# A segment softmax on all 128 partitions, with its penalties and masks made before the main loop

### What is the reference?

```python
alpha = jnp.einsum('ehq,qk,ehk->eh', q[dst], Wdot, k)
amax = jax.ops.segment_max(alpha, dst, num_segments=n)
ealpha = jnp.exp(alpha - amax[dst])
denom = jax.ops.segment_sum(ealpha, dst, num_segments=n)
attn = ealpha / denom[dst]
out = jax.ops.segment_sum(attn[..., None] * v, dst, num_segments=n)
```

### Which lines change?

The stretches become 16 with 8 heads each: 128 partitions of 6500 (CH = 16, CG = 13, CE = 6500), the last one padded. Early in the kernel, VectorE makes three rows of bf16 from `dst`: the penalty between neighbouring edges, and two masks, which are 0 where an edge has the destination of its stretch's first (or last) edge and -1e30 elsewhere. They are stored in DRAM as `pens`. The penalties are loaded before the main loop, the masks after it. The border work is done by two scans. In place of the second pair of scans, each mask plus the carry goes into the maximum by a pass without a dependence along the row, in four pieces; exponential and transposes back follow piece by piece, and the copies from PSUM are shared by VectorE and ScalarE.

```diff
-    CH = 10
-    CE = E // CH
-    CG = (E // GE) // CH
+    CH = 16
+    CG = -(-E // (GE * CH))
+    CE = CG * GE
+    CUT = 4
+    DP = CH * CUT
+    DE = CE // CUT
+    DF = E // DE
+    BUF = 10000
+    PIECES = [(0, 4), (4, 7), (7, 10), (10, 13)]
...
-        pen = bufP[0:CHH, 0:CE + 1]
+        al = bufA[:, 0:CE]
+        run = bufR[:, 0:CE]
+        pen = bufR[:, BUF - CE // 2 - 1:BUF].bitcast(BF16)[:, 0:CE + 1]
+        not_first = bufA[:, CE:CE + CE // 2].bitcast(BF16)
+        not_last = bufP[:, 0:CE]
...
             sp.wait_ge(s_zero, 1)
+            sp.wait_ge(s_dpair0, 1)
+            parts_of_rows = dst[0:DF * DE].rearrange("(p e) -> p e", e=DE)
+            whole_rows = dst[0:E // CE * CE].rearrange("(r e) -> r e", e=CE)
+            with nc.allow_non_contiguous_dma(reason="one value for each part of a row"):
+                sp.dma_start(dst_pair[0:DF, 1:DE + 1], parts_of_rows).then_inc(s_dpair, 16)
+                sp.dma_start(dst_pair[DF:DF + 1, 1:1 + E - DF * DE], dst[DF * DE:E].rearrange("(p e) -> p e", p=1)).then_inc(s_dpair, 16)
+                sp.dma_start(dst_pair[1:DF + 1, 0:1], parts_of_rows[:, DE - 1:DE]).then_inc(s_dpair, 16)
+                for u in range(CUT):
+                    sp.dma_start(dst_ends[u:DP - CUT:CUT, :], whole_rows[:, 0:CE:CE - 1]).then_inc(s_dpair, 16)
+                sp.dma_start(dst_ends[DP - CUT:DP, 0:1], dst[E // CE * CE:E // CE * CE + 1].partition_broadcast(CUT)).then_inc(s_dpair, 16)
...
+            sp.wait_ge(s_pen_rows, 1)
+            with nc.allow_non_contiguous_dma(reason="a single value behind the rows"):
+                sp.dma_start(pens[:, 0:DP * DE].rearrange("w (p e) -> p w e", e=DE), pen_rows).then_inc(s_pen_st, 16)
+                sp.dma_start(pens[0:1, DP * DE:DP * DE + 1], pen_rows[DP - 1:DP, 1, 0:1]).then_inc(s_pen_st, 16)
...
             sp.wait_ge(s_qst, 16)
+            sp.wait_ge(s_pen_st, 32)
+
+            def load_row(tile, w, r, n, landed):
+                sp.dma_start(tile[r * H:(r + 1) * H, 0:n], pens[w, r * CE:r * CE + n].partition_broadcast(H)).then_inc(landed, 16)
+
+            for r in range(CH):
+                load_row(pen, 0, r, CE + 1, s_pen)
             sp.wait_ge(s_goal, 1)
             load_q(0, 0)
...
-            sp.wait_ge(s_halo, 1)
             sp.wait_ge(s_alpha, SB)
-            dview = bufR[0:CHH, :].bitcast(I32)
-            for c in range(CH):
-                sp.dma_start(dview[c * H:(c + 1) * H, :], dst[c * CE:(c + 1) * CE].partition_broadcast(H)).then_inc(s_dsts, 16)
...
+            for q in range(2):
+                sp.wait_ge(s_values_st[q], 16 * IT)
+            for tile, w, landed in ((not_last, 2, s_not_last), (not_first, 1, s_not_first)):
+                for r in range(CH):
+                    load_row(tile, w, r, CE, landed)
...
+            for n, (a, b) in enumerate(PIECES):
+                act.wait_ge(s_sub, n + 1)
+                act.activation(al[:, a * GE:b * GE], al[:, a * GE:b * GE], ACT.Exp).then_inc(s_exp, 1)
+                if n >= 1:
+                    weights(*PIECES[n - 1])
+            weights(*PIECES[-1])
...
+            dve.wait_ge(s_dpair, 16 * (4 + CUT))
+            link(dve.tensor_copy(dst_ends_f[:, :], dst_ends[:, :]))
+            dve.tensor_tensor(pen_rows[:, 0, :], dst_pair[:, 1:DE + 1], dst_pair[:, 0:DE], ALU.not_equal)
+            for w in range(2):
+                link(dve.tensor_scalar(pen_rows[:, 1 + w, :], dst_pair[:, 1:DE + 1], dst_ends_f[:, w:w + 1], BIG, ALU.not_equal, ALU.mult))
+            link(dve.tensor_scalar(pen_rows[:, 0, :], pen_rows[:, 0, :], BIG, None, ALU.mult))
+            dve.sem_inc(s_pen_rows, 1)
...
-            link(dve.tensor_tensor(pen[:, 1:CE], dview[:, 1:CE], dview[:, 0:CE - 1], ALU.not_equal))
...
-            for f, b in zip(range(1, CH), range(CH - 2, -1, -1)):
...
+            dve.tensor_tensor_scan(flat(row_E[:, 0]), flat(row_pen[:, 0]), flat(last_of), BIG, ALU.add, ALU.max)
+            link(dve.tensor_tensor_scan(flat(row_E[:, 1])[:, ::-1], flat(row_pen[:, 1])[:, ::-1], flat(first_of)[:, ::-1], BIG, ALU.add, ALU.max))
...
-            link(dve.tensor_tensor_scan(run, pen[:, 0:CE], run, carry[:, 0:1], ALU.add, ALU.max))
-            link(dve.memset(pen[:, CE:CE + 1], 0.0))
-            link(dve.tensor_tensor_scan(run[:, ::-1], pen[:, CE:0:-1], run[:, ::-1], carry[:, 1:2], ALU.add, ALU.max))
-            dve.tensor_tensor(al, al, run, ALU.subtract).then_inc(s_sub, 1)
...
+            def subtract(a, b):
+                e = slice(a * GE, b * GE)
+                link(dve.scalar_tensor_tensor(out=run[:, e], in0=not_first[:, e], scalar=carry[:, 0:1], in1=run[:, e], op0=ALU.add, op1=ALU.max))
+                link(dve.scalar_tensor_tensor(out=run[:, e], in0=not_last[:, e], scalar=carry[:, 1:2], in1=run[:, e], op0=ALU.add, op1=ALU.max))
+                dve.tensor_tensor(al[:, e], al[:, e], run[:, e], ALU.subtract).then_inc(s_sub, 1)
...
+            for n, (a, b) in enumerate(PIECES):
+                subtract(a, b)
+                if n >= 2:
+                    weights(*PIECES[n - 2])
```

More of the change, by code:

```diff
@@ L67, in gnn @@
     NG = [(g, min(4, NB - g)) for g in range(0, NB, 4)]
-    assert N == NB * P and E == IT * 2 * GE and SA == SK[0] * QA and TWO % 2 == 0 and E == CH * CE and GW * WA == 4 * P
+    assert N == NB * P and E == IT * 2 * GE and SA == SK[0] * QA and TWO % 2 == 0 and CHH == 128 and CE == CUT * DE and PIECES[-1][1] == CG and GW * WA == 4 * P
     ctx = ExitStack()
@@ L82, in gnn @@
         local_dst = dram("local_dst", (SB, GE), BF16)
+        pens = dram("pens", (3, CH * CE + 8), BF16)
         v_table = dram("v_table", (NC, 128, G * W))
@@ L144, in gnn @@
         rad = sb("rad", [P, 2, G, DK + D])
-        alpha_mem = sb("alpha_em", [128, T * H])
+        alpha_mem = sb("alpha_em", [128, CH * CG * G * H])
         alpha_em = alpha_mem[0:P, :]
@@ L149, in gnn @@
         W_parts = alpha_em[0:A, 5000 + 6 * D:5000 + 6 * D + 9 * D // 2].bitcast(BF16).rearrange("a (t m f) -> a t m f", t=3, m=3)
-        bufA = sb("bufA", [128, CE])
-        bufR = sb("bufR", [128, CE])
-        bufP = sb("bufP", [128, CE + 2], BF16)
+        bufA = sb("bufA", [128, BUF])
+        bufR = sb("bufR", [128, BUF])
+        bufP = sb("bufP", [128, BUF + 2], BF16)
         adj_sb = [alpha_mem[:, 0:GW * PW // 2].bitcast(BF16).rearrange("p (w c) -> p w c", w=GW),
@@ L162, in gnn @@
         vo = v_mem[0:P, :].rearrange("p (q j f) -> p q j f", q=2, j=G)
-        keep_row, junk_row, late_row = (bufP[0:1, 4800 + 2 * SA * n:4800 + 2 * SA * (n + 1)].bitcast(F32) for n in range(3))
+        keep_row, junk_row, late_row = (bufP[0:1, 4900 + 2 * SA * n:4900 + 2 * SA * (n + 1)].bitcast(F32) for n in range(3))
         q_now = bufP[:, 9600:9600 + 2 * QP * DK].rearrange("p (k c) -> p k c", k=2)
-        al = bufA[0:CHH, :]
-        run = bufR[0:CHH, :]
-        pen = bufP[0:CHH, 0:CE + 1]
-        dst_s = sb("dst_s", [CHH, 1], I32)
+        al = bufA[:, 0:CE]
[3 more added lines that the diff above has]
+        not_last = bufP[:, 0:CE]
+        dst_pair = bufR[0:DP, 7850:7850 + DE + 1].bitcast(I32)
+        dst_ends = sb("dst_ends", [DP, 2], I32)
+        dst_ends_f = sb("dst_ends_f", [DP, 2])
+        pen_rows = bufP[0:DP, 0:3 * DE].rearrange("p (w e) -> p w e", w=3)
         tmp = bufA[0:P, 0:NB * D]
@@ L187, in gnn @@
         xT = bufR[:, 5500:6500].rearrange("p (q e) -> p q e", q=2)
-        relaid = bufR[0:P, 0:T * H]
+        relaid = bufR[0:P, 0:CH * CG * G * H].rearrange("p (k j r h) -> p k j r h", k=CG, j=G, r=CH)
         gs = bufA[0:P, 0:4 * G * W].rearrange("p (s j w) -> p s j w", s=4, j=G)
@@ L194, in gnn @@
         q_parts = bufR[0:P, 0:NB * QP * DK // 2].bitcast(BF16).rearrange("p (b t k) -> p b t k", b=NB, t=QP)
-        dl_rows = bufR[0:QB, 8000:8000 + SK[1] * GE // 2].bitcast(BF16).rearrange("s (k j p) -> s k j p", k=SK[1], j=G)
+        dl_rows = bufR[0:QB, N:N + SK[1] * GE // 2].bitcast(BF16).rearrange("s (k j p) -> s k j p", k=SK[1], j=G)
         acc = bufP[0:P, 0:2 * NB * W].bitcast(F32).rearrange("p (b w) -> p b w", b=NB)
@@ L198, in gnn @@
         carry = sb("carry", [CHH, 2])
-        row_end = sb("row_end", [1, 4, CHH])
+        row_end = sb("row_end", [1, 4, H, CH])
+        row_pen = sb("row_pen", [1, 2, H, CH])
+        row_E = sb("row_E", [1, 2, H, CH])
         row_c = sb("row_c", [1, 2, CHH])
-        row_E = sb("row_E", [1, 2, CHH])
         st25 = sb("st25", [P, 4, NB])
@@ L243, in gnn @@
         s_afree = sem("s_afree")
-        s_relaid, s_halo, s_dsts, s_alT, s_alc = (sem(n) for n in ("s_relaid", "s_halo", "s_dsts", "s_alT", "s_alc"))
+        s_dpair0, s_dpair, s_pen_rows, s_pen_st, s_pen, s_not_first, s_not_last = (sem(n) for n in ("s_dpair0", "s_dpair", "s_pen_rows", "s_pen_st", "s_pen", "s_not_first", "s_not_last"))
+        s_relaid, s_alT, s_alc, s_ala = (sem(n) for n in ("s_relaid", "s_alT", "s_alc", "s_ala"))
         s_endsd, s_endT, s_carT, s_rowE = (sem(n) for n in ("s_endsd", "s_endT", "s_carT", "s_rowE"))
```

(109 more changed lines are left out.)

### What does the profiler show before the change?

How to read it: one execution, slowest core, us unless ns; L and a number is a source line. 1 busy time by engine, 2 the same in 40 slices (tenths; PEclk the granted TensorE clock), 3 DMA queues, 4 the chain that set the end, 5 groups by cost and what they waited for, 6 DMA issues and landing times.

```text
span 3499.0 us, 75076 instructions
## 1 busy us (share of the span) xinstructions
PE 2426.2 (69%) x15875; PEld 1967.3 (56%) x15875; DVE 2415.6 (69%) x6713; ACT 1048.2 (30%) x2088; POOL 1353.4 (39%) x1058
## 2 busy tenths in 40 slices
PE   2477777777777777777777778764007777598995
PEld 1366666666666666666666677663006666344442
DVE  4787777777777777777777777764397999602103
ACT  1244444444444444444444444431000000101100
POOL 4443444444443434444444455520006999100000
PEclk7587878778778787877778888875557999798997
DMA  3233333333333333333333344431205666243330
GB/s 73 45 89 90 89 90 89 90 91 89 92 88 91 88 90 89 90 89 90 91 88 91 95 101 102 103 94 36 33 0 144 185 185 185 88 157 147 157 147 29
DMA packets 545340, 341.26 MB, mean 98 GB/s; under 512 B 435312, under 2 KB 475700, under 8 KB 542901
## 3 DMA queue, kind: packets, MB, share of 16 engines
q1 hardware_dynamic: 460100, 255.23, 27.7%
q0 software_dynamic: 69056, 54.09, 7.0%
q10 hardware_dynamic: 16128, 31.20, 3.3%
HBM read 234.72 MB, written 104.59 MB: 97 GB/s over the span
## 4 chain that ended last, share of the span: by engine, by line
SPq 45%; issue 19%; PE 19%; DVE 11%; DVEq 2%; another core or an unknown queue 2%; POOL 1%; ACT 1%; DMA 1%; POOLq 0%; ACTq 0%
SPq L359 12%; PE bank L929 9%; SPq L360 8%; PE bank L891 5%; SPq L379 5%; SPq L380 5%; SPq L353 3%; SPq L347 3%; SPq L354 2%; SPq L385 2%; SPq L350 2%; DVE bufP L1307 2%; DVEq L1310 1%; PE bank L819 1%
## 5 line engine op out<-in xcount | busy, mean ns | idle before, releaser
L532 POOL DMA_INDIRECT xg<-in_x_dram,idx_slot x800 | 976.6, 1221 | 1261.9 <-ACT idx_slot L573 1078.7
L819 PE MATMUL bank<-bufP,bufR 125*125 125x64 bf16 x2688 | 238.6, 246 | 407.4 <-ACT bufR L581 289.6
L800 PE MATMUL bank<-W2c,bufA 128*125 128x192 f32 x1600 | 507.2, 407 | 0.1
L819 PEld LDWEIGHTS bank<-bufP,bufR 125*125 125x125 bf16 x2688 | 213.2, 165 | 457.7 <-ACT bufR L581 187.0
L551 POOL TENSOR_TENSOR bufA<-bufR,alpha_em 125x544 f32<-125x544 f32 x224 | 335.1, 1533 | 338.4 <-issue 336.2
L1144 DVE TENSOR_SCALAR bufR<-iota_pair,pairA 125x250 bf16<-125x250 f16 x1424 | 461.3, 326 | 0.0
L1143 DVE TENSOR_SCALAR bufR<-iota_p,loA 125x125 bf16<-125x125 bf16 x1424 | 439.1, 312 | 0.0
L802 PE MATMUL bank<-Wlv,bufA 128*125 128x128 f32 x1600 | 420.5, 351 | 0.0
L614 ACT CAST bufR<-bufR 125x500 bf16<-125x500 f32 x356 | 215.7, 606 | 593.9 <-DMA adj<-bufR 589.1
L800 PEld LDWEIGHTS bank<-W2c,bufA 128*125 128x125 f32 x1600 | 345.7, 251 | 54.9 <-issue 33.9
L810 PE MATMUL bank<-bufR 125*125 125x250 bf16 x1424 | 267.5, 319 | 150.2 <-DVE bufR L1154 114.8
(11 more groups left out here) (230 smaller groups left out, 3804.6 us busy)
## 6 DMA issues: line engine op xcount, KB each, us to landing
v_table<-bufP SPq DMA_DIRECT2D x200, 272.0 KB, 3.4
adj<-bufR SPq DMA_DIRECT2D x714, 62.5 KB
bufR<-v_table ACTq DMA_DIRECT2D x112, 272.0 KB, 3.0
bufR<-v_table SPq DMA_DIRECT2D x112, 272.0 KB, 3.0
alpha_em<-adj SPq DMA_DIRECT2D x9, 3125.0 KB, 9.8
bufA<-adj SPq DMA_DIRECT2D x9, 3125.0 KB, 9.9
bufR<-local_dst SPq DMA_DIRECT2D x224, 125.0 KB, 3.2
xg<-in_x_dram,idx_slot POOLq DMA_INDIRECT x800
```

What stands on the lines that cost most here:

```text
L532: pool.indirect_dma_start(xg[:, q * G + j, :], None, x, bass.IndirectOffsetOnAxis(ap=idx_slot[:, q, j:j + 1], axis=0)).then_inc(s_x_rows[q ...
L800: pe.matmul(pair_bank(j // 2)[:, j % 2, 0:DK + D], lhsT=hidT[:, q, e], rhs=W2c[:, :], start=True, stop=True)
L819: mm = pe.matmul(bank[0][0:P, j * DK:(j + 1) * DK], lhsT=ohT[:, k, j * P:(j + 1) * P], rhs=q_now[0:P, k, t * DK:(t + 1) * DK], start=(t == ...
```

### What were the times without the change?

| | before |
|---|---|
| time, median of 3 | 3501.91 us |
| profiled execution | 3500.96 us, span 3499.0 us |
| PE busy | 2426.2 us (69%) |
| DVE (VectorE) busy | 2415.6 us (69%) |
| ACT (ScalarE) busy | 1048.2 us (30%) |
| POOL (GpSimd) busy | 1353.4 us (39%) |
| chain that ended last | SPq 45%, issue 19%, PE 19%, DVE 11% |

### Did it help?

The edit saved 3.1% of the run time.

The kernel after takes 3392.44 us (median; 3390.81 to 3395.34) beside 3503.01 us for the kernel before in the same comparison: a ratio of 0.9694, 95% interval 0.9682 to 0.9706. It is 110.6 us faster. The forecast was 3380 us, with 3355 to 3405 us as its range.

A forecast was written before the change was run, and what follows sets the result against it. The prediction took the stage behind the main loop as one 228 us chain without overlap, and the loop as having no spare capacity. 3502 - 139 + 18 = 3381 us; it predicted 3380 us, between 3355 and 3405 us.

The forecast's parts named there:

- the stage would shrink by 139 us: Softmax stage behind the main loop: a 228 us chain without overlap would end near 2512 us, saving 139 us.
- masks all loaded 58 us after the stage's start: Start of the stage: 3.3 MB of masks begin loading and are in near 2481 us by the old rate.
- the 10 us forecast: Before the carry passes: the carries are ready near 2471 us, so about 10 us of waiting for masks remain.
- two first scans in 27 us: In the stage: the two scans at 6500 of 10000 elements take 27 us.
- the carry exchange in 4 us: After the first scans: some 4 us, because two scans stand in for 54 small instructions.
- the passes and the subtraction in 21.5 us: After the carries: two multi-operand passes and a subtraction take 21.5 us, replacing scans of 42 us and a 10.6 us subtraction.
- a tail of 8 us: End of the stage: exponentials and transposes back run in pieces behind the passes, leaving a tail of about 8 us.
- the old return: End of the stage before the change: 27 us of return, counted beside an 8.5 us exponential.
- The price at the start: Before the main loop: preparation costs 18 us in the end, since the loop has no spare capacity to catch up.
- The penalty loads: SyncE's queue ahead of the first q load: sixteen loads, 1.66 MB, take 28 us, of which 18 us remain.
- VectorE's new work: Early in the kernel, near 25 us: it hides behind GpSimd's gathers.
- The other side: Broadcast loads at a quarter rate: masks take 230 us, the start loses 100 us, about 3600 us; slower given 0.02.

### Why was the prediction right?

The change made the kernel 110.6 us faster. The main cause is a softmax stage behind the main loop that runs alone on the chip and went from 228.6 to 88.0 us; 34.5 us were given back ahead of it, and 2.2 us gained behind it. The softmax stage means here everything from the reordering of the logits to the weights copied back.

The 140.6 us of the stage have three parts, each measured with a kernel that has only some of the change:

| kernel | stage | starts later than before by | time |
|---|---|---|---|
| before | 228.6 us | | 3501 to 3503 us |
| 128 partitions of 6500, short carry exchange, return in pieces | 162.8 us | -0.9 us | 3436.55 us |
| and penalties made before the main loop | 96.3 us | 34.7 us | 3401.93 us |
| and mask passes instead of the second scans (the change) | 88.0 us | 34.5 us | 3392.44 us |

- *The layout, with the short carry exchange and the return in pieces.* 65.8 us of the stage and, as it costs nothing elsewhere, 64.6 us of the time. A scan takes 21.0 us for rows of 10000 and 13.7 us for rows of 6500, and there were four: 29.2 us. From the last scan to the end of the stage it is 18.4 us instead of 38.3, since the rows are shorter, 13 groups of transposes stand where 20 stood, and the exponential and the return run beside the subtraction. The rest is in the reordering, the making of the penalties and the carry exchange.
- *The preparation ahead.* 66.5 us of the stage, which are the 57.5 us in which VectorE waited for dst and some 9 us of penalty making. But its price is some 35 us earlier in the kernel, so its net worth by the medians is 34.6 us (3436.55 to 3401.93 us).
- *The mask passes.* 8.3 us in the stage. They take two multi-operand instructions of 2.3 us for 2000 elements, and all of them with their subtractions take 25.4 us, not much less than the 27.7 us of two scans alone. What they bring is that they can be cut, so that exponential and transposes begin after the first piece: behind the last subtraction come 8.7 us, where 18.4 us came behind the last scan. 4.3 us of waiting for the masks stand against it.

**The stage was forecast rightly, from the rows of the kernel before.** The forecast said that the stage would shrink by 139 us, to about 89 us; it shrank by 140.6 us. Its terms: masks all loaded 58 us after the stage's start by the old transfer rate (53.7 us measured, 4.3 us of waiting instead of the 10 us forecast); two first scans in 27 us (27.5 measured); the carry exchange in 4 us (5.2 measured, from the end of the scans to the carries in PSUM); the passes and the subtraction in 21.5 us (25.4 measured, of which 2.7 us are two copies of weights between them and the wait for one); a tail of 8 us (8.7 measured). That the sum comes out within 2 us is in part luck: the masks came 4 us earlier than forecast and the passes took 4 us longer. Added up, the forecast's own terms give an end at 2510.5 us and not 2512, and it put the old return at 27 us, where that is the exponential and the return together (27.7 us; the return alone took 19.1 us). Neither changes the outcome.

**The price at the start was sized too small: 18 us forecast, 34.5 us measured.** This term is the one that was mis-sized; of its 16.5 us the stage and what follows it pay back 4 us, and the time came out 12 us above the forecast, inside a range that allowed for 25. It has three parts.
- The penalty loads. 1.66 MB stand in SyncE's queue ahead of the loads of the first steps; the forecast had 18 us for them, and 16 us are measured. Their packets ran for 21 us, where the forecast had 28 us by the old rate. The two issues of edge loads behind them took 8.6 and 6.0 us where they took 0.8 and 1.3 us before.
- The loads of dst from which the penalties are made: 10 us, forecast as nothing. The forecast said that VectorE's new work would run near 25 us and hide behind GpSimd's gathers. It left out that this work first needs its loads: VectorE waited 24.8 us for them and began at 51 us. TensorE in turn waited 47.9 us for VectorE (17.5 us before), and its first product with a weight moved from 31.5 to 61.3 us. The loads also stand ahead of the weights in SyncE's queue, where four of them, with two values for each stretch, took 19.9 us to issue. With these loads left out and VectorE's new instructions kept, the tables were done as early as before the change, and the kernel took 3370.94 us where it took 3393.97 us with them (in both the penalty loads were issued from ScalarE's queue). So the loads are the cause, and not the instructions. How much of the 10 us is VectorE's wait and how much the place in the queue is not shown; with the loads and VectorE's work both put behind the weights, the kernel took 3405.73 us, and VectorE waited 26.8 us there.
- The main loop: 8.3 us, not forecast. Its steps are about 0.6% slower at the same granted clock of 0.79 (3991 VectorE instructions in 1500 us, 4017 before). In the kernel with the layout alone they are not slower (4015). From the first store to the stage the loop loses 21 us with the dst loads and VectorE's work put behind the weights, and 3 us with these loads left out, whose loop has the same instructions. So the loss goes with the start of the kernel and not with the softmax's layout; what in the loop is slower was not found, and stays open.

**The other side did not come.** The fear was that the broadcast loads would run at a quarter of the old rate. They ran at the old rate: 67 and 56 GB/s in the two halves of the mask loads, where the old dst loads had 62 and 47 GB/s. What sets that rate here is how many engines one transfer keeps at work. With 16 rows instead of 8 in each, the same 3.3 MB moved at 112 GB/s and the engines' busy share rose from 0.51 to 0.87, while the trace's packets show the same 1.59 us for a row of 13000 bytes. The Trainium skill says in "DMA: Bandwidth & Descriptors", section "Why a DMA increments its semaphore by 16 and not by 1", that the number of engines at work is the largest one up to 16 that divides the slowest dimension of both sides of the transfer, here 8 and 16; this case's runs agree with it (shares of 0.51 and 0.87). With 16 rows in each transfer the kernel took 3387.9 us, 4.5 us less by the medians; the intervals of the two overlap. At the end only 4.3 us of waiting was left to save.

A scan takes 2.1 ns for each element of a row (13.7 us for 6500), the subtraction 1.1 ns (2.24 us for 2000). The Trainium skill says in "DVE: opcode table, instruction layouts, handler registers and perf-mode slots", section "Datapath and trigger behaviour", that the scan runs at half throughput; the trace agrees.

### What carries over to other kernels?

A stage that runs alone can be priced step by step from its own rows; here the sum held to 2 us, with misses of 4 us in single steps. Work moved ahead of a busy loop is not free because its engine is idle there. Here VectorE's wait for the moved work's inputs (24.8 us) held up what came behind it in VectorE's own program. Read the rows of the queue that issues the transfers, and what stands behind them in the queue and behind the wait. Before a pass is made cleverer, look at its layout: here all partitions, with a shorter exchange and a return in pieces, were worth 64.6 us after all costs, more than the two other parts of the change together (44.1 us). What the number of partitions is worth by itself was not measured.

### What did the runs show of the hardware that was not expected?

- A transfer of 8 rows of 13 KB keeps 8 of 16 DMA engines at work; the packets of two sets of masks ran for 51 us so, and for 26 us with 16 rows in each transfer (112 GB/s).
- Four small loads, with two 4-byte values for each stretch, held SyncE for 19.9 us at 25 us and for 16.6 us at 75 us, so their cost does not come only from the 1.6 MB node load that stood ahead of them at the first place.
- While sixteen loads from ScalarE's queue were under way, SyncE's issues were slow too: one took 10.5 us, where the same load took 0.95 us before the change, and the chain names an edge load for 18.5 us.
